# Running sum of a perceiver's cross-attention kept in the layout of the products, with its factors spread by transfers

### What is the reference?

```python
q = rmsnorm((layernorm(x) @ Wq + bq)) ; k = rmsnorm(ctx @ Wk + bk) ; v = ctx @ Wv + bv   # 16 query heads, 4 key heads, HD 128
scores = einsum('bhsd,bhed->bhse', q, k) / sqrt(128) + mask          # s = 256 queries, e = 4096 context rows
probs = softmax(scores)
x = x + einsum('bhse,bhed->bhsd', probs, v).reshape(b, s, 2048) @ Wo
x = x + differential_attention(layernorm(x))                          # 16 heads of 32, two softmaxes
x = x + ffn(layernorm(x))        # weights ternary-quantized in groups of 64
```

### Which lines change?

The running sum o is kept as the products come out (head dimension on the partitions, heads and queries along the row). No unit's product is turned back, and the finished sum isn't turned for the projection. Part 0 writes each product straight to o, with no scaling. Alpha and the reciprocal of the sum now have to run along the row and be the same on all partitions: ScalarE's queue stores the 128 x 4 numbers to a buffer in DRAM (a, g) and loads them back spread over all 128 partitions (R, t). Pool multiplies by alpha (F) a few steps before it adds the unit's product (J); in part 3 it also multiplies by the reciprocal, and VectorE does both for the last unit. Qe comes one step later.

```diff
-    ternary_lag = {"Qb": 3, "Qc": 5, "Qd": 6, "Qe": 7, "Qf": 8, "Qg": 11}
+    ternary_lag = {"Qb": 3, "Qc": 5, "Qd": 6, "Qe": 8, "Qf": 8, "Qg": 11}
...
-            if e == (1 if last else 4) and u >= 1:
+            if e == 0 and part >= 1:
+                order.append(("a", part, u))
+            if e == 2 and part >= 1:
+                order.append(("R", part, u))
+            if e == 2 and last:
+                order.append(("g", part, u))
+            if e == 2 and u >= 1 and part >= 1:
                 order.append(("J", part, u - 1))
+            if e == 1 and last:
+                order.append(("r", part, u))
+            if e == 5 and last:
+                order.append(("t", part, u))
+            if e == 7 and part >= 1:
+                order.append(("F", part, u))
...
-                if e == 4 and u >= 1:
+                if e == 5 and u >= 1:
                     order.append(("O", part, u - 1))
-                if e == 5 and u >= 1:
+                if e == 6 and u >= 1:
...
-    add(PARTS - 1, "b10 J7 b8 h0 b14 q0 O7 q1 Z7 m0 m1 k0 n1 h1 v0 k1 v1")
+    add(PARTS - 1, "b10 J7 b8 h0 b14 O7 Z7 q0 q1 m0 m1 k0 n1 h1 v0 k1 v1")
...
+        def by_head(a):
+            return a.rearrange("p (h q) -> p h q", h=GROUP)
+
+        def turned(a):
+            return a.rearrange("p (q h) -> p h q", h=GROUP)
...
-                elif what == "J":
-                    unit = part * UNITS + i
-                    pe.wait_ge(oT_done, unit + 1)
-                    wait_free(turn_free, oN_done, unit + 1)
-                    for r in range(GROUP):
-                        last = nc.tensor.transpose(ps_turn[:, r * P:(r + 1) * P], oT[:, r * P:(r + 1) * P],
-                                                   ident[:, :])
-                    last.then_inc(oN_ps, 1)
...
-                elif what == "O":
-                    pe.wait_ge(joined, part * UNITS + i + 1)
-                    wait_free(turn_free, oF_lo_done, i + 1)
-                    for r in range(GROUP):
-                        last = nc.tensor.transpose(ps_turn[:, r * P:(r + 1) * P], o[:, i, r * HD:(r + 1) * HD],
-                                                   ident[:, :])
-                    last.then_inc(oF_ps, 1)
...
+                elif what == "U" and part == 0:
+                    act.wait_ge(pv_done, (i + 1) * ET)
+                    act.wait_ge(qT_ps, UNITS)
+                    nc.scalar.copy(o[:, i, :], ps_oT[:, :]).then_inc(oT_done, 1)
+                elif what == "U" and (part < PARTS - 1 or i < UNITS - 1):
+                    k = (part - 1) * UNITS + i
+                    act.wait_ge(pv_done, (part * UNITS + i + 1) * ET)
+                    if k >= 1:
+                        act.wait_ge(joined, k)
                     nc.scalar.copy(oT[:, :], ps_oT[:, :]).then_inc(oT_done, 1)
...
+                elif what == "a":
+                    k = (part - 1) * UNITS + i
+                    act.wait_ge(alpha_done, k + 1)
+                    nc.scalar.dma_start(factor_dram[k % 2], alpha[:, k % 2, :]).then_inc(alpha_stored[k % 2], 16)
+                elif what == "R":
+                    k = (part - 1) * UNITS + i
+                    act.wait_ge(alpha_stored[k % 2], (k // 2 + 1) * 16)
+                    if k >= 1:
+                        act.wait_ge(o_scaled, k)
+                    nc.scalar.dma_start(alphaB[:, :], factor_dram[k % 2].rearrange("q h -> (q h)").partition_broadcast(P))\
+                      .then_inc(alphaB_in, 16)
+                elif what == "g":
+                    act.wait_ge(rtotal_done, i + 1)
+                    nc.scalar.dma_start(factor_dram[2 + i % 2], rtotal[:, i, :]).then_inc(rtotal_stored[i % 2], 16)
+                elif what == "t":
+                    act.wait_ge(rtotal_stored[i % 2], (i // 2 + 1) * 16)
+                    if i >= 1:
+                        act.wait_ge(joined, (PARTS - 2) * UNITS + i)
...
+                    nc.scalar.dma_start(rB[:, :], factor_dram[2 + i % 2].rearrange("q h -> (q h)").partition_broadcast(P))\
+                      .then_inc(rB_in, 16)
...
-                    act.wait_ge(oF_ps, i + 1)
+                    act.wait_ge(joined, (part - 1) * UNITS + i + 1)
...
+                elif what == "F":
+                    k = (part - 1) * UNITS + i
+                    pool.wait_ge(alphaB_in, (k + 1) * 16)
+                    if part == 1:
+                        pool.wait_ge(oT_done, i + 1)
+                    nc.gpsimd.tensor_tensor(by_head(o[:, i, :]), by_head(o[:, i, :]), turned(alphaB[:, :]), ALU.mult)\
                       .then_inc(o_scaled, 1)
...
+                elif what == "J" and (part < PARTS - 1 or i < UNITS - 1):
+                    k = (part - 1) * UNITS + i
+                    pool.wait_ge(o_scaled, k + 1)
+                    pool.wait_ge(oT_done, part * UNITS + i + 1)
+                    if part < PARTS - 1:
+                        nc.gpsimd.tensor_tensor(o[:, i, :], o[:, i, :], oT[:, :], ALU.add).then_inc(joined, 1)
+                    else:
+                        nc.gpsimd.tensor_tensor(o[:, i, :], o[:, i, :], oT[:, :], ALU.add).then_inc(o_summed, 1)
+                        pool.wait_ge(o_summed, i + 1)
+                        pool.wait_ge(rB_in, (i + 1) * 16)
+                        nc.gpsimd.tensor_tensor(by_head(o[:, i, :]), by_head(o[:, i, :]), turned(rB[:, :]), ALU.mult)\
+                          .then_inc(joined, 1)
```

More of the change, by code:

```diff
@@ L172, in cross_order @@
                     order.append(("P", part, output_weights.index(n)))
-        if not last:
+        if 1 <= part and not last:
             order.append(("J", part, UNITS - 1))
-    add(PARTS - 1, "b10 J7 b8 h0 b14 q0 O7 q1 Z7 m0 m1 k0 n1 h1 v0 k1 v1")
+    add(PARTS - 1, "b10 J7 b8 h0 b14 O7 Z7 q0 q1 m0 m1 k0 n1 h1 v0 k1 v1")
     return order
 def cross_attention_stage(nc, ident, ident16, neghalf, headeps, ones, p, mask_sb, o, tw, ins, q_dram, ternary_dram,
-                          dw, dw_in, diff_inputs):
+                          factor_dram, dw, dw_in, diff_inputs):
     d_kT, d_v, d_qm, fold, subs = diff_inputs
@@ L196, in cross_attention_stage @@
         oT = m.sb("oT", [P, BANK])
-        oN = m.sb("oN", [P, BANK])
+        alphaB = m.sb("alphaB", [P, BANK])
         w_hi = [m.sb(f"w_hi{i}", [P, DC, BANK], F32R) for i in range(2)]
@@ L244, in cross_attention_stage @@
         kb = m.sb("kb", [P, BANK])
+        rB = kb
         kn = m.sb("kn", [P, BANK])
@@ L253, in cross_attention_stage @@
         rtotal = m.sb("rtotal", [P, UNITS, GROUP])
-        beta = m.sb("beta", [P, UNITS, GROUP])
         part_sum = m.sb("part_sum", [P, 2, GROUP])
@@ L334, in cross_attention_stage @@
         oT_done = m.sem("oT_done")
-        oN_ps = m.sem("oN_ps")
-        oN_done = m.sem("oN_done")
+        alpha_stored = [m.sem(f"alpha_stored{i}") for i in range(2)]
+        alphaB_in = m.sem("alphaB_in")
+        rtotal_stored = [m.sem(f"rtotal_stored{i}") for i in range(2)]
+        rB_in = m.sem("rB_in")
+        o_summed = m.sem("o_summed")
         init_done = m.sem("init_done")
@@ L345, in cross_attention_stage @@
         rtotal_done = m.sem("rtotal_done")
-        beta_done = m.sem("beta_done")
-        oF_ps = m.sem("oF_ps")
         oF_hi_done = m.sem("oF_hi_done")
@@ L490, in _ @@
                 elif what == "O" and i == 2 * QT - 1:
-                    sp.wait_ge(oF_ps, 2 * QT)
+                    sp.wait_ge(oF_lo_done, 2 * QT)
                     for t in range(QT):
@@ L678, in _ @@
                     pe.wait_ge(dw_in[0], 16)
-                    pe.wait_ge(oT_done, PARTS * UNITS)
+                    pe.wait_ge(o_summed, UNITS)
                     for j in range(2):
@@ L699, in _ @@
                     pe.wait_ge(dw_in[2], 16)
-                    pe.wait_ge(oF_lo_done, UNITS)
+                    pe.wait_ge(kT_lo_done, PARTS * ET)
                     for c in range(DC):
@@ L775, in _ @@
                 elif what == "B":
[L776 to L780, removed]
+                    if part == 0:
+                        act.wait_ge(scored, (i + 1) * USC)
+                    else:
+                        k = (part - 1) * UNITS + i
+                        act.wait_ge(diff_done, k + 1)
+                        if k >= 2:
+                            act.wait_ge(alpha_stored[k % 2], k // 2 * 16)
+                            act.wait_ge(total_scaled, k - 1)
+                        nc.scalar.activation(alpha[:, k % 2, :], diff[:, k % 2, :], ACT.Exp).then_inc(alpha_done, 1)
                     nc.scalar.copy(max_old[:, i, :], max_new[:, i, :]).then_inc(max_kept, 1)
@@ L787, in _ @@
                     nc.scalar.copy(pT_hi[:, n % 2, :], ps_pT[n % 2][:, :]).then_inc(pT_hi_done, 1)
[L788 to L792, removed]
-                    nc.scalar.copy(oT[:, :], ps_oT[:, :]).then_inc(oT_done, 1)
[L794 to L799, removed]
+                elif what == "U" and part == 0:
[7 more added lines that the diff above has]
+                        act.wait_ge(joined, k)
```

(66 more changed lines are left out.)

### Where does the old version spend its time?

The page is one execution under the profiler, slowest core; times in us unless marked ns, Lnnn a source line. Parts: engine busy times, 40 slices in busy tenths (PEclk is TensorE's granted clock), DMA queues, the critical chain, the costliest instruction groups (busy, mean ns, idle before and its releaser), DMA issues. The chain is left out here.

```text
span 909.5 us, 14777 instructions; the slowest of 8 cores (904.3 to 909.5 us)
## 1 busy us (share of the span) xinstructions
PE 850.6 (94%) x4926; PEld 672.6 (74%) x4926; DVE 608.2 (67%) x1456; ACT 493.9 (54%) x1016; POOL 416.5 (46%) x478
## 2 busy tenths in 40 slices
PE   7979999999999999999999999999998898999897
PEld 6756677777776777777767777777676676768785
DVE  4765678786655787876557878764688787753433
ACT  3454378776333687763337877633376666631411
POOL 2356118884441188844311888443116666210012
PEclk9999999999999999999999999999999999999989
DMA  8625113333010133330111333300113432220720
GB/s 251 189 81 185 34 49 99 93 99 117 13 35 31 52 99 93 100 116 13 36 35 49 99 92 102 114 12 25 47 47 106 125 111 78 79 97 1 226 100 7
DMA packets 42203, 75.83 MB, mean 83 GB/s; under 512 B 4560, under 2 KB 16848, under 8 KB 41104
## 3 DMA queue, kind: packets, MB, share of 16 engines
q1 hardware_dynamic: 42128, 74.89, 26.6%
HBM read 64.26 MB, written 10.62 MB: 82 GB/s over the span
## 5 line engine op out<-in xcount | busy, mean ns | idle before, releaser
L787 ACT CAST x_pT_hi<-x_ps_pT 128x512 fp32r<-128x512 f32 x256 | 149.9, 586 | 138.0 <-PE x_ps_oT L622 125.2
L597 PE MATMUL x_ps_s<-x_kT_hi,x_q 128*128 128x512 f32 x512 | 213.4, 422 | 10.8 <-DVE x_max_new L949 7.9
L964 DVE TENSOR_TENSOR x_pT_lo<-x_ps_pT,x_pT_hi 128x512 fp32r<-128x512 f32 x256 | 175.9, 688 | 70.7 <-ACT x_pT_hi L787 68.9
L610 PE MATMUL x_ps_pT<-all_ident,all_p 128*128 128x128 f32 x1024 | 153.9, 273 | 3.6 <-DVE x_pT_lo L964 3.6
L610 PEld LDWEIGHTS x_ps_pT<-all_ident,all_p 128*128 128x128 f32 x1024 | 126.5, 141 | 38.9 <-DVE x_pT_lo L964 7.9
L772 ACT ACTIVATE all_p<-all_p,x_max_new 128x1024 f32<-128x1024 f32 x128 | 147.6, 1153 | 5.9 <-DVE x_max_new L949 5.7
L597 PEld LDWEIGHTS x_ps_s<-x_kT_hi,x_q 128*128 128x128 f32 x512 | 96.6, 189 | 40.5 <-DVE x_max_new L949 8.9
L622 PE MATMUL x_ps_oT<-x_pT_hi,x_v_hi 128*128 128x512 f32 x256 | 121.6, 475 | 2.4 <-ACT x_oT L793 2.4
L949 DVE CUSTOM_DVE_ANT_0 all_p<-x_ps_s,all_mask,x_max_mid 128x512 f32<-128x512 f32 x128 | 94.6, 744 | 11.5 <-PE x_ps_s L597 11.5
L949 DVE CUSTOM_DVE_ANT_0 all_p<-x_ps_s,all_mask,x_max_old 128x512 f32<-128x512 f32 x128 | 94.6, 743 | 10.3 <-DMA all_mask<-in_mask 5.8
L622 PE MATMUL x_ps_oT<-x_pT_lo,x_v_hi 128*128 128x512 f32 x256 | 101.1, 395 | 0.0
(11 more groups left out here) (224 smaller groups left out, 1687.2 us busy)
## 6 DMA issues: line engine op xcount, KB each, us to landing
x_q<-q_dram SPq DMA_DIRECT2D x30, 512.0 KB, 3.6
all_tw<-in_ffn_w SPq DMA_DIRECT2D x48, 256.0 KB, 2.8
x_c_in<-in_context SPq DMA_DIRECT2D x32, 256.0 KB, 3.0
ternary_dram<-x_tr SPq DMA_DIRECT2D x48, 128.0 KB, 2.8
all_p<-in_Wq SPq DMA_DIRECT2D x4, 1024.0 KB, 13.0
q_dram<-x_q SPq DMA_DIRECT2D x8, 512.0 KB, 3.0
all_mask<-in_mask SPq DMA_DIRECT2D x8, 512.0 KB, 6.5
x_c_in<-in_Wo SPq DMA_DIRECT2D x8, 512.0 KB, 3.9
```

The lines of the kernel that those rows point to most:

```text
L597: last = nc.tensor.matmul(ps_s[n % 2][:, :], q[:, unit % 2, a, r * P:(r + 1) * P], b[:, u // QT, c * BANK:(c + 1) * BANK], start=(k == 0), ...
L610: last = nc.tensor.transpose(ps_pT[n % 2][:, r * P:(r + 1) * P], p[:, u % 2, r, e * P:(e + 1) * P], ident[:, :])
L787: nc.scalar.copy(pT_hi[:, n % 2, :], ps_pT[n % 2][:, :]).then_inc(pT_hi_done, 1)
L964: nc.vector.tensor_tensor(pT_lo[:, n % 2, :], ps_pT[n % 2][:, :], f32(pT_hi[:, n % 2, :]), ALU.subtract).then_inc(pT_lo_done, 1)
```

### How fast was the old version?

| | before |
|---|---|
| time, median of 3 (lowest to highest) | 911.19 us (910.76 to 914.97) |
| the profiled execution's own time, and its span | 911.58 us, 909.5 us |
| TensorE busy | 850.6 us, 94% |
| VectorE busy | 608.2 us, 67% |
| ScalarE busy | 493.9 us, 54% |
| Pool busy | 416.5 us, 46% |
| granted clock of TensorE, mean of a core | 0.988 to 0.994 |

### What was predicted before the run?

TensorE, 94% busy, was taken to bound the kernel where the change acts. 911.2 - 17.2 (transpose groups) - 4 (waits) - 2 (end) + 3 (transfers) = 891 us, stated as 892 us for likely VectorE waits, range 884 to 902.

### Did it help?

Slower: a run takes 5.7% more time than it did.

The kernel after takes 966.22 us in the median of four runs, against 911.42 us for the kernel before beside it: ratio 1.0574, with a 95% interval of 1.0542 to 1.0607. (Single executions ran up to 1,011 us, with the cores of one die disturbed; apart from this median of four they enter no time, ratio or interval here.) The forecast was 892 us.

What follows compares the result with a forecast made beforehand.

Steps and rivals of the forecast that it cites:

- The stores and spread loads cost about 3 us, mostly hidden: ScalarE's queue: 32 small stores and 32 spread loads added; issuing and occasional late landings cost ScalarE, through casts TensorE, 3 us.
- two steps, 3.7 us, between a store and its wait: ScalarE's order: two steps, about 3.7 us, before its wait; a 128 KB store landed in 2.8 us, so mostly hidden.
- The 40 groups of transposes free 17.2 us: TensorE: 32 groups turning products back and 8 turning finished sums go, each holding up 0.43 us, 17.2 us in all.
- waits for VectorE: Part of the freed time likely turns into waits for VectorE, so the sum of 891 us was stated as 892 us.
- 4 us of waits at those groups would go: TensorE idled 8.1 us ahead of the removed transpose groups, for the bank or ScalarE's copy; half counted as gone, 4 us.
- The end would be 2 us shorter: After the last unit, the way to the projection loses two transposes and two passes through a bank, about 2 us.
- Pool's passes take what they took, and its backlog is covered: Pool: passes stay 1.10 and 1.34 us; part 3 adds about 2.4 us per unit, about 5 us until ScalarE asks.
- The strongest way to the other side: ScalarE waits for landed factors or Pool's backlog, 32 to 40 times, eating 23 us: about 918 us; chance of slower 0.07.

### Why was the prediction wrong?

It forecast 892 us, and the kernel took 966.2 us (ratio 1.0574 to 911.4 us). The main cause is the factors' transfers on ScalarE's queue, with the waits for them: with Qe at seven steps the kernel took 945.6 us (ratio 1.0364), and with the transfers and the waits for them left out as well 912.5 us (1.0012), which is 32 us of the 52 lost (0.0574 x 911.4). (ScalarE's waits for Pool's last product, which stood with the loads, went with them.) The second is the later Qe, 19 us. The ledger, each step on top of the one above:

| kernel | ratio | us of 911.4 |
|---|---|---|
| after | 1.0574 | |
| Qe at seven steps | 1.0364 | -19 |
| spread loads of 2 KB | 1.0121 | -22 |
| no transfer of a factor | 1.0012 | -10 |
| old order at the end | 0.9950 | -6 |

**The stores and spread loads cost about 3 us, mostly hidden.** This is the step that failed: the term was mis-sized by a factor of ten, 32 us. In parts 1 and 2, where only alpha is moved, hiding it worked nearly: with Qe at seven a part took 183.4 and 183.1 us with the transfers and 181.4 and 181.2 without. In part 3, where the reciprocals are moved too, six units took 156.7 us with them and 126.9 without.

Four things were in it. First, the landing was taken from a store of 128 KB on another queue (2.8 us), but the 2 KB of reciprocals landed after 8.7 us in the median and 12.5 at worst. They were stored right behind a 256 KB load on the same queue; stored ahead of it they landed after 4.8 us, and the kernel took 955.3 us (ratio 1.0472). The Trainium skill, page "DMA: Bandwidth & Descriptors", section "Queues, rings and completion order", says that each DMA engine takes the descriptors of one ring in ring order; the trace agrees (8.7 us behind the load, 4.8 ahead of it).

Second, a spread load was not priced at all. It took 7.2 us to land, at 2.4 times the engine time per megabyte, and the others became slower: the loads of q landed after 6.2 us instead of 3.6; with spread loads of 2 KB and nothing else changed the ratio fell from 1.0574 to 1.0325, 23 us.

Third, ScalarE has to see the first transfer landed before it issues the second, in its own order, with the casts that feed TensorE behind: it stood 7.77 us in the worst unit, and 2 to 5 us in three others. The same page, section "Anatomy of one DMA — SWDGE (gpsimd) path", has it that a wait for a semaphore happens on the issuing sequencer; the 7.77 us agree. The prediction counted two steps, 3.7 us, between a store and its wait; for the reciprocals the list has three, 5.2 us in that worst unit, and the landing of 12.5 us was still beyond them. Taking away one such wait only moved it: without the reciprocals' transfers, the rest at 2 KB, the kernel stayed at 922.8 us against 924.4, and ScalarE stood 5.35 us at alpha's store.

Fourth, TensorE's granted clock fell behind such waits, from 1.00 to 0.51 over the 12 matmuls after the worst one. No run puts the transfers on another queue, so what ScalarE's place in it costs is known only as the 10 us that loads of 2 KB still cost, and these include Pool's and VectorE's waits for the factors.

**Qe one step later.** The prediction gave this line of the diff no term. Qe is VectorE's, and Pool's next pass stands in the list at the same step 8. With Qe moved there too, Pool finds it not done (83.7 us idle ahead of that pass, 37.2 before), releases the buffer late, and ScalarE, which needs the buffer for the next piece, waits 28.1 us in place of 1.5. It shows even where no factor is spread: 68.6 us for four units of part 0, 61.0 with Qe at seven.

**The 40 groups of transposes free 17.2 us.** This failed too, and the sum hid it. In the two kernels without transfers, Qe at seven, TensorE stood 8.2 and 9.9 us ahead at the first unit of part 3 (669.4 and 667.7 against 677.6 us), for 24 groups left out, and 24 x 0.43 = 10.3; but that they agree is luck. Up to the first unit of part 1, 8 groups went with 7.5 and 8.2 us: there the scaling and the addition go too. In the two stretches behind it 16 groups gave nothing in the one kernel and 1.6 us in the other, in place of 6.9.

There VectorE's comparison of the quantization took 963 ns in place of 465, and TensorE's idle time rose from 5.8 to 7.9 us in the stretch up to part 2: the freed time turned into waits for VectorE, for which the prediction had taken off 1 us. The comparison is at 420 ns in part 0, where Pool makes no pass over a sum; that it is slowed by running beside these passes is likely, but no run shows it. Six units of part 3 took 126.9 and 128.5 us against 124.8 before, though 12 groups were gone. Z now waits for the halves of the sum (9.8 us of waits for `x_cT_lo` in the second of these kernels, 0.5 us before). The trace shows a part of why: VectorE's half takes 1,052 ns in place of 744, and in one unit ScalarE's half was done at 727.8 us while VectorE, which first stood 1.08 us at a pass of Pool's quantization, began its own at 729.4. How much of the waits this makes stays open; cutting Pool's passes over the sums there, with transfers of 2 KB in place, changed nothing (ratio 1.0119 against 1.0121).

**4 us of waits at those groups would go.** Not seen apart. TensorE's idle time fell from 6.1 to 3.5 us in the stretch of part 0, and rose in the ones behind it.

**The end would be 2 us shorter.** It was longer: 54.4 us from the last but one unit to the next stage, 41.9 before. The copies and transposes are gone, but Z7 now stands ahead of q0 and q1, so that TensorE has less to do while the last sum is finished. Put back, with no transfers, the order gave 6 us (912.5 to 906.9), and the stretch took 42.3 us: even then the 2 us didn't come.

**Pool's passes take what they took, and its backlog is covered.** Its product with alpha took 1.59 us, not 1.10, the addition 1.39, as counted (1.34). Cutting its passes in part 3 changed nothing with the transfers in place; without them it wasn't tried.

**The strongest way to the other side** was named rightly, ScalarE standing at a landed factor, and given 918 us and a chance of 0.07. It was counted as a microsecond or so beyond the lead, 32 to 40 times; the waits for a store recorded on ScalarE in the kernel after were four, of 2.2 to 7.8 us, 17.8 us in all, and TensorE waited at all eight Z, 28.6 us in all.

So the idea alone, with its costs of moving factors and the new end order taken away, is worth 5 us (ratio 0.9950), not 20.

### What carries over to other kernels?

An engine that issues a transfer and has to see it landed before it issues the next stands there with all its other work. If that engine feeds the bottleneck, place the wait by the worst landing of a small transfer amid the real traffic and behind what the same queue was just given, not by the median of some other transfer, or (which no run here tried) put the pair on a queue whose engine has nothing else to do. Price a spread load at least as the bytes it writes, not those it reads, and look for whom it slows. Read every number in a diff, a lag changed by one too: here it put two engines that were a step apart into the same step and cost 19 us. And check a gain stretch by stretch: a total that agrees with the forecast can be made of one part that gave twice as much and two that gave almost nothing.

### What did the runs show of the hardware?

- A load that spreads 2 KB from DRAM over 128 partitions (256 KB written) landed after 7.2 us (alpha) and 5.7 us (reciprocals) in the median; plain loads of 256 KB in the same run after 2.8 us (`x_c_in<-in_context`) and 3.9 us (`all_tw<-in_ffn_w`), others after 6.6 us (`all_o<-in_x`) to 13.5 us (`all_mask<-in_bq`). Its queue took 0.89% of the 16 engines' time per megabyte, the other 0.37%; with the store issued ahead of the load it was 0.69% against 0.36%, with Qe at seven 0.95% against 0.38%.
- Stores of 2 KB (16 bytes from each of 128 partitions) landed after 2.3 us (alpha, spread loads of 2 KB) to 8.7 us (reciprocals behind a spread load of 256 KB) in the median of a run, and after 12.5 us in the worst case. With spread loads of 2 KB the reciprocals' took 3.0 us in one kernel and 6.3 us in another.
- Pool's product of a sum with a factor read with a step of four floats took 1.59 us, against 1.10 us with one number per partition and head. The Trainium skill, page "GPSIMD Engine Reference", section "Performance pitfalls for Q7 kernels", states about +50% for reads whose step is over 8 bytes; here the step is 16 bytes and the measured surplus 45%.
- VectorE's comparison of two bfloat16 tiles in SBUF (128x512) took 420 ns in the part without Pool's passes over the sums and 963 ns in the next, with Pool's quantization passes in both; in the kernel before it took 465 ns.
- After an idle time of 8.33 us TensorE ran Z with 0.43 us from matmul to matmul, against 0.23 us in the kernel before (797.33, 797.56, 797.79 us), that is at 1.2 instead of 2.4 GHz: the granted clock was 1.00 ahead of the idle time, 0.51 over these 12 matmuls and 1.00 behind them. Six of this trace's eight waits ahead of Z were followed by such slow matmuls. From unit 24 to unit 30 the granted clock was 0.91 where it had been 1.00 before:

```profile
690.50:846.00 155.50, 117.81 (x543) 87.60 (x542) 96.58 (x192) 79.92 (x157) 86.42 (x78) 0.91 0.51 109
```

So part of such a wait is paid twice, once idle and once slow.
